# Chunks of 16, 16, 14 and 10 gathered slots, with part of the slot sums on TensorE, in the last stage of a fused layer

### What does this kernel compute?

```python
src = jnp.concatenate([edge_index[0], loops])
dst = jnp.concatenate([edge_index[1], loops])
e = jax.nn.leaky_relu(a_src[src] + a_dst[dst], negative_slope=0.2)
e_max = jax.ops.segment_max(e, dst, num_segments=M)
ee = jnp.exp(e - e_max[dst])
denom = jax.ops.segment_sum(ee, dst, num_segments=M)
alpha = ee / (denom[dst] + 1e-16)
msg = h[src] * alpha[:, :, None]
agg = jax.ops.segment_sum(msg, dst, num_segments=M).reshape(M, HEADS * NUM_EXPERTS) + b_gat
scores = _layernorm(agg, ln_gamma, ln_beta).reshape(M, HEADS, NUM_EXPERTS).mean(1)
topk_s, topk_i = jax.lax.top_k(scores, TOP_K)
w = jax.nn.softmax(topk_s, axis=-1)
for ei in range(NUM_EXPERTS):
    g = jnp.where(topk_i == ei, w, 0.0).sum(-1)
    hh = jax.nn.gelu(x @ W1[ei] + b1[ei], approximate=False)
    out = out + g[..., None] * (hh @ W2[ei] + b2[ei])
```

### What was edited?

The chunks are 16, 16, 14 and 10 slots. VectorE multiplies first, and for heads 0 and 1 it no longer sums over the slots: TensorE does, with one product by the identity for each slot, accumulated in PSUM (128 columns, float32, read with a stride of one chunk), and VectorE adds the result to the accumulator one chunk later, or after the loop for the last chunk. In TensorE's order the sums of chunks 0 and 1 stand behind expert steps 5 and 6, those of chunks 2 and 3 behind the last one. ScalarE writes the exponentials over the weights in SBUF instead of into PSUM. It does steps 2 and 3 ahead of the exponentials of chunk 0, steps 4 and 5 behind them, and steps 6 and 7 behind those of chunk 1.

```diff
--- before.py
+++ after.py
@@ -36,13 +36,16 @@
 TPQ = NT // OMQ
 DVE_TAPS = [5, 4] + [3] * (NT - 2)
 NPO = T // P
-W_AT = (0, 14, 28, 42, W)
+W_AT = (0, 16, 32, 46, W)
+PE_HEADS = 2
 WCH = len(W_AT) - 1
 COUNT_AT, BASE_AT, TABLE_AT = (4, 7), 9, 13
 HATS_AT = (2, 5, 8)
 WC_MAX = max(b - a for a, b in zip(W_AT, W_AT[1:]))
 POOL_NODES = 5
-EARLY, MIDDLE = 2, 5
+EARLY, MIDDLE = 2, 4
+HIDDEN_AFTER = ((4, 5), (6, 7), (), ())
+SUMS_AFTER = (5, 6)
 HEADS, EXP = 4, 4
 HE = HEADS * EXP
 ROW = HE + HEADS
@@ -285,8 +288,8 @@
         def chunk_products(wc):
             return prod[:, 0:HE * NPO * wc].rearrange("p (h x j w) -> p h x j w", h=HEADS, x=EXP, j=NPO)
 
-        def chunk_exp(wc):
-            return banks(2, 2)[:, 0:HEADS * NPO * wc].rearrange("p (h j w) -> p h j w", h=HEADS, j=NPO)
+        def chunk_sums(c):
+            return ps[:, 2 + c % 2, 0:PE_HEADS * EXP * NPO]
 
         def chunk_rows(wc):
             return nb_t[:, 0:ROW * wc].rearrange("p (r w) -> p r w", r=ROW)
@@ -348,7 +351,7 @@
             own_ready base_psum base_read pay_ready ell_psum idx_ready left_psum left_count left_known
             ell_read look_read b_psum b_made c_psum bx_ready bx_put da_ready scan_ready c_ready g_ready g_used da_zero yg_ready
             fold_in fold_const fold_psum fold_ready rest_t_psum rest_t_ready b2_ready t2_psum stats2 t2_ready v_ready vt_psum vt_ready h_psum h_ready tab_out last_in nb_in0 nb_in1 nb_in2 nb_in3 e_in exp_ready
-            hid_psum hid_ready eo_psum eo_read gate_ready
+            prod_ready sums_done hid_psum hid_ready eo_psum eo_read gate_ready
             left_step pause_step left_idx_ready left_row_in left_out left_in left_e left_exp late_ready out_ready out2_ready out_done""".split()
         s = {n: sem(n) for n in names}
         block = ctx.enter_context(nc.Block())
@@ -893,6 +896,15 @@
                                   start=False, stop=True, skip_group_check=True)
                 m.then_inc(s["eo_psum"], 1)
 
+            def slot_sums(c):
+
+                wc = W_AT[c + 1] - W_AT[c]
+                slots = prod[:, 0:PE_HEADS * EXP * NPO * wc].rearrange("p (q w) -> p q w", w=wc)
+                pe.wait_ge(s["prod_ready"], c + 1)
+                for w in range(wc):
+                    m = pe.matmul(chunk_sums(c), ident[:], slots[:, :, w], start=(w == 0), stop=(w == wc - 1))
+                m.then_inc(s["sums_done"], 1)
+
             pe.wait_ge(s["b2_ready"], 1)
             pe.wait_ge(s["vt_ready"], 2)
             pe.wait_ge(s["t2_ready"], 3)
@@ -906,7 +918,11 @@
                 m.then_inc(s["hid_psum"], 1)
                 if n:
                     expert_out(n - 1)
+                if n in SUMS_AFTER:
+                    slot_sums(SUMS_AFTER.index(n))
             expert_out(2 * EXP - 1)
+            for c in range(len(SUMS_AFTER), WCH):
+                slot_sums(c)
 
 
         @block.scalar
@@ -1127,9 +1143,9 @@
                 act.wait_ge(s["e_in"], c + 2)
                 f(g1[:], g1[:], ACT.Exp).then_inc(s["exp_ready"], 1)
                 e_w = chunk_weights(W_AT[c + 1] - W_AT[c])
-                f(chunk_exp(W_AT[c + 1] - W_AT[c]), e_w, ACT.Exp).then_inc(s["exp_ready"], 1)
-                if MIDDLE + c < 2 * EXP:
-                    hidden(MIDDLE + c)
+                f(e_w, e_w, ACT.Exp).then_inc(s["exp_ready"], 1)
+                for n in HIDDEN_AFTER[c]:
+                    hidden(n)
             act.wait_ge(s["ln_var"], 10)
             f(gs[:, 4, :], gs[:, 3, :], ACT.Sqrt).then_inc(s["ln_std"], 1)
             act.wait_ge(s["ln_var"], 11)
@@ -1712,10 +1728,16 @@
                         at = r * LEFT_ROUND + c * LEFT_COLUMN + 4
                         left_edges(r * 8 + c, c, at)
 
+            def add_sums(c):
+
+                v.wait_ge(s["sums_done"], c + 1)
+                k(tt(acc[:, 0:PE_HEADS], acc[:, 0:PE_HEADS],
+                     chunk_sums(c).rearrange("p (h x j) -> p h x j", h=PE_HEADS, x=EXP), ALU.add))
+
             for c in range(WCH):
 
                 ww, wc = slice(W_AT[c], W_AT[c + 1]), W_AT[c + 1] - W_AT[c]
-                e_w, p_w, x_w, n_w = chunk_weights(wc), chunk_products(wc), chunk_exp(wc), chunk_rows(wc)
+                e_w, p_w, n_w = chunk_weights(wc), chunk_products(wc), chunk_rows(wc)
                 v.wait_ge(s[f"nb_in{c}"], 16 * wc)
                 k(v.tensor_copy(n_w, nb[:, ww, :].rearrange("p w r -> p r w")))
                 k(tt(e_w, a_e[:, :, :, ww], bc(n_w[:, HE:ROW], 2, NPO), ALU.add))
@@ -1728,16 +1750,22 @@
                 tt(flat(e_w), flat(e_w), bc(mc2, 2, wc), ALU.subtract).then_inc(s["e_in"], 1)
                 v.wait_ge(s["exp_ready"], 2 * c + 3)
                 k.go(tt(den[:], den[:], g1[:], ALU.mult))
+                if c:
+                    add_sums(c - 1)
                 k(tt(acc[:], acc[:], bc(g1[:], 2, EXP), ALU.mult))
                 v.wait_ge(s["exp_ready"], 2 * c + 4)
-                k(v.tensor_reduce(out=mx[:], in_=x_w, axis=AX, op=ALU.add))
+                for h in range(HEADS):
+                    m = tt(p_w[:, h], bc(e_w[:, h], 1, EXP), bc(n_w[:, EXP * h:EXP * h + EXP], 2, NPO), ALU.mult)
+                    if h == PE_HEADS - 1:
+                        m.then_inc(s["prod_ready"], 1)
+                    else:
+                        k.go(m)
+                k.wait()
+                k(v.tensor_reduce(out=mx[:], in_=e_w, axis=AX, op=ALU.add))
                 k.go(tt(den[:], den[:], mx[:], ALU.add))
-                for h in range(HEADS):
-
-                    k.go(tt(p_w[:, h], bc(x_w[:, h], 1, EXP), bc(n_w[:, EXP * h:EXP * h + EXP], 2, NPO), ALU.mult))
-                k.wait()
-                k(v.tensor_reduce(out=g4[:], in_=p_w, axis=AX, op=ALU.add))
-                k(tt(acc[:], acc[:], g4[:], ALU.add))
+                k(v.tensor_reduce(out=g4[:, PE_HEADS:HEADS], in_=p_w[:, PE_HEADS:HEADS], axis=AX, op=ALU.add))
+                k(tt(acc[:, PE_HEADS:HEADS], acc[:, PE_HEADS:HEADS], g4[:, PE_HEADS:HEADS], ALU.add))
+            add_sums(WCH - 1)
 
             k(ts(den[:], den[:], 1e-16, None, ALU.add))
             k(v.reciprocal(den[:], den[:]))
```

### Where does the old version spend its time?

How to read it: one execution, slowest core, us unless ns; L and a number is a source line. 1 busy time by engine, 2 the same in 40 slices (tenths; PEclk the granted TensorE clock), 3 DMA queues, 4 the chain that set the end, 5 groups by cost and what they waited for, 6 DMA issues and landing times.

```text
span 674.1 us, 7717 instructions
## 1 busy us (share of the span) xinstructions
PE 496.8 (74%) x2557; PEld 309.7 (46%) x2557; DVE 525.7 (78%) x831; ACT 320.0 (47%) x380; POOL 346.3 (51%) x198
## 2 busy tenths in 40 slices
PE   2659989997984968785877888888788978963200
PEld 2148869786874863331322333333233564742200
DVE  4999797995698340677688899989989657389997
ACT  1432313414340326878677687677777504332210
POOL 5152152553242000256678889789979707777203
PEclk9855688886895887995999999999999975555555
DMA  7410000000000010000000000000000000011000
GB/s 200 107 23 0 1 1 2 2 10 1 1 9 0 9 27 17 1 0 0 0 0 0 1 0 0 0 1 0 0 0 0 2 10 8 9 8 8 4 0 31
DMA packets 17968, 8.34 MB, mean 12 GB/s; under 512 B 14832, under 2 KB 17168, under 8 KB 17680
## 3 DMA queue, kind: packets, MB, share of 16 engines
q1 hardware_dynamic: 16144, 7.35, 4.0%
q0 software_dynamic: 1792, 0.58, 1.5%
HBM read 6.67 MB, written 1.25 MB: 12 GB/s over the span
## 4 chain that ended last, share of the span: by engine, by line
PE 35%; DVE 33%; ACT 11%; issue 11%; POOL 7%; DMA 1%; ACTq 0%; POOLq 0%; DVEq 0%; SPq 0%
PE ps L639 8%; POOL arena L530 6%; PE ps L802 5%; DVE arena L1549 4%; PE ps L680 3%; DVE arena L1328 3%; DVE ps L1539 3%; PE ps L661 2%; DVE arena L1737 2%; DVE g L1739 2%; PE ps L892 2%; PE ps L624 2%; ACT arena L1062 2%; PE ps L905 2%; PE ps L735 1%
## 5 line engine op out<-in xcount | busy, mean ns | idle before, releaser
L530 POOL TENSOR_TENSOR arena<-arena 128x1024 f32<-128x1024 f32 x64 | 150.2, 2358 | 38.1 <-PE ps L802 13.3
L1549 DVE TENSOR_TENSOR_SCAN arena<-arena,ps 128x1024 f32<-128x1024 f32 x64 | 144.6, 2280 | 15.3 <-ACT arena L1062 11.1
L802 PE MATMUL ps<-arena,ident 128*128 128x512 f32 x256 | 122.5, 605 | 16.0 <-POOL arena L530 15.7
L495 POOL TENSOR_TENSOR arena<-arena 128x1536 f32<-128x1536 f32 (+2 forms) x16 | 64.3, 4024 | 113.8 <-DVE arena L1232 58.4
L639 PE MATMUL ps<-arena 128*128 128x64 f32 x576 | 83.1, 316 | 12.6 <-DVE x_tok L1260 12.6
L639 PEld LDWEIGHTS ps<-arena 128*128 128x128 f32 x576 | 82.3, 232 | 13.2 <-issue 13.1
L1069 ACT ACTIVATE arena<-ps 128x1024 f32<-128x1024 f32 x64 | 65.2, 1018 | 29.1 <-POOL arena L530 23.5
L802 PEld LDWEIGHTS ps<-arena,ident 128*128 128x128 f32 x256 | 46.9, 191 | 68.6 <-issue 36.7
L568 POOL DMA_INDIRECT arena<-node_rows,src_idx x56 | 55.9, 998 | 37.1 <-DMA node_rows<-hrow 20.3
L1062 ACT ACTIVATE arena<-arena,neg_a 128x1020 f32<-128x1020 f32 x64 | 72.9, 1139 | 0.6 <-DVE arena L1531 0.4
L795 PE MATMUL ps<-arena,sel 96*128 96x512 bf16 x160 | 50.1, 395 | 29.3 <-ACT arena L1069 12.0
(11 more groups left out here) (343 smaller groups left out, 780.3 us busy)
## 6 DMA issues: line engine op xcount, KB each, us to landing
arena<-dram_edges SPq DMA_DIRECT2D x2, 1024.0 KB, 8.7
arena<-dram_x SPq DMA_DIRECT2D x2, 512.0 KB, 4.9
arena<-node_rows,src_idx POOLq DMA_INDIRECT x56, 2.8
x_tok<-dram_x SPq DMA_DIRECT2D x1, 512.0 KB, 11.0
res_scratch<-x_tok SPq DMA_DIRECT2D x4, 128.0 KB, 2.0
arena<-res_scratch SPq DMA_DIRECT2D x1, 512.0 KB, 3.3
w<-dram_w SPq DMA_DIRECT2D x3, 128.0 KB, 2.6
arena<-dram_f_conv_w SPq DMA_DIRECT2D x1, 256.0 KB, 11.2
```

Source lines behind the costliest of these rows:

```text
L495: g.tensor_tensor(s_buf[i % 2][:, kk], wy[:, i, kk].unsqueeze(3).to_broadcast([P, nk, HEIGHT, WIDTH]), wx[:, i, kk].unsqueeze(2).to_broadc ...
L530: g.tensor_tensor(gg[r % 2], hh[r % 2], cs[r % 2], ALU.mult).then_inc(s["g_ready"], 1)
L802: m = pe.matmul(ps[:, 4 + q, :], ident[:], gg[e][:, 512 * q:512 * q + 512], start=False, stop=True, skip_group_check=True)
L1549: v.tensor_tensor_scan(o, x0, x1, 0.0, ALU.mult, ALU.add).then_inc(s["scan_ready"], 1)
```

### What were the times without the change?

| | |
|---|---|
| median of 3 executions | 674.17 us (674.03 to 675.77) |
| the profiled execution, its own time | 675.92 us |
| its span | 674.1 us |
| VectorE starts chunks 0, 1, 2, 3 at | 576.5, 602.0, 618.8, 635.5 us |
| ScalarE's exponentials of chunk 0 | 591.1 to 592.2 us |
| ScalarE's two copies of the first half's outputs | 587.8 to 589.8 us |
| VectorE is through the last chunk at | 652.3 us |
| granted TensorE clock from 560 us on | 0.50 |

### Faster or slower?

New time over old: 0.9957, so close to no change.

The changed kernel takes 671.34 us (median of 20 executions, 668.35 to 672.77), the kernel before 674.02 us (20 executions, 669.73 to 676.59). The ratio is 0.9957, with a 95% interval of 0.9941 to 0.9972: faster by 0.4%, or 2.7 us, where 5.8 us were forecast.

The account below looks back on a forecast made before the run. VectorE was taken to bound the last part until GpSimd's gathers became the limit. Accumulation to 645.1 us, 0.5 exposed and a 0.3 add gave 645.9 against 652.3: 6.4 us gained, less hand-overs, so 668.4 us, range 665.5 to 673.0.

Parts of the forecast that it names:

- the 6.4 us that the forecast added up: Last part of the kernel: accumulation ends at 645.9 us against 652.3, a gain of 6.4 us before some hand-overs.
- The wait for the exponentials of chunk 0 goes.: VectorE's 9 us wait in chunk 0: exponentials placed ahead of step 4 and two copies start once scores are ready.
- The reduces over the slots halve, 7.5 us in all.: VectorE's reduce in each chunk: 3.89 us halves, saving about 1.9 us each, 7.5 us in all.
- TensorE's sums cost 0.47 us a slot, the last ones are exposed by 0.5 us.: TensorE's new sums: 7.6 us for 16 slots, 4.7 us for the last 10; 0.5 us stays exposed at the end.
- The feared queue: Step 7 behind chunk 1's sums: at 0.64 us a slot chunk 2's exponentials come 3.4 us late, time about 673 us.
- The rival in which strided reads cost 0.9 us a slot: TensorE's strided reads make every sum late, giving 687 us; strongest way to slower, an outcome given 0.05.
- From the start of chunk 2, the third, to the end of the accumulation 27.6 us.: Last two chunks: from 618.3 us, 14 slots take about 14.8 us and 10 about 12; exposed sum and add end at 645.9.
- GpSimd's gathers become the limit.: Slots usable 2.9 us after issue limit the gain: 579.0 us for chunk 0, 600.2 for chunk 1, 618.3 for chunk 2.
- The step that missed: Slot 45's gather: usable for chunk 2 at 618.3 us, only 0.5 us before the old start.

### Why the prediction had the direction right and the gain twice too large

The main cause of what was measured: the change has two effects of opposite sign. It takes work and a wait off VectorE, and it holds up GpSimd's gathers, because ScalarE now leaves the exponentials in SBUF and the products therefore read both inputs from SBUF. VectorE soon waits for gathered slots, so the second effect takes back about half of the first: the last slot of the third chunk is issued 3.5 us later, of the 6.4 us that the forecast added up. The cleanest test is on the kernel before: with only ScalarE's activations placed anew it took 671.31 us, and with the exponentials in SBUF besides 675.06 us, with gathers of 1.7 us beside the products where they had been 0.95. And the other way round: the changed kernel with the gathered rows of each chunk in PSUM instead of SBUF took 668.78 us, 5.6 us less than before (ratio 0.9915, 0.9898 to 0.9932), where the change itself gave 2.7 us (0.9957, 0.9941 to 0.9972). That run frees the first add of each chunk of its second SBUF input too, so its gathers are even earlier than before the change: the last slot of the third chunk is issued 57.4 us after the first gather, against 58.7 us before and 62.2 us with the change. Some 1.3 us of its gain are thus more than an undoing.

Point by point:

- *The wait for the exponentials of chunk 0 goes.* Right. The 9 us of waiting became 0.3 us.
- *The reduces over the slots halve, 7.5 us in all.* Right: the four took 15.5 us before and 8.05 us after (2.28, 2.28, 2.01 and 1.48 us).
- *TensorE's sums cost 0.47 us a slot, the last ones are exposed by 0.5 us.* Right within 6% for the cost: 7.18 us for 16 slots (7.6 forecast) and 4.92 for the last 10 (4.7), exposed by 0.78 us. In part this is luck: the price of 0.23 us a record was read from products of 64 and 84 columns at granted clocks of 0.50 and 0.74 and taken to hold for 128; the products of 64 columns then ran in 0.12 us where the clock was 1.00, and the sums did not. The working has two slips that hardly count: 16 times 0.47 us is 7.5 us, and 4.7 us of sums against 4.5 us of VectorE's work leave 0.2 us exposed, not 0.5. The feared queue (expert step 7 stands behind the sums of chunk 1 on TensorE and could delay the exponentials of chunk 2) did not arise: the GELU of step 7 ended at 620.2 us and the scores of chunk 2 were ready at 627.1 us. The rival in which strided reads cost 0.9 us a slot, to 687 us, is refuted by the same rows.
- *From the start of chunk 2, the third, to the end of the accumulation 27.6 us.* Right: 621.29 to 648.98, 27.7 us.
- *GpSimd's gathers become the limit.* Right as a step, and its number is the one that was wrong. The forecast took the issue times of the kernel before as they stood, slot 45 (the last of chunk 2) at 58.7 us after slot 0 and usable 2.9 us later. Measured: issued at 62.2 us, usable 3.5 us later, so chunk 2 started 4.1 us late. Of that 3.5 us are gathers held up and 0.6 us the longer way from issue to use. Two gathers of 1.97 us beside the products make 2.1 of the 3.5 us; most of the rest lies beside the first add and the leaky ReLU, which had two SBUF inputs before as well. With the same chunk sizes and placement, but the exponentials in PSUM and all sums on VectorE, slot 45 was issued at 59.1 us, so 3.1 us of the 3.5 came with the exponentials and the sums; and the sums as such do not hold it up, as it came at 57.4 us with them where the rows lay in PSUM. The sum's gain of 6.4 us less 4.1 is 2.3 us, and the traces have 2.2 (117.5 - 115.3 us from slot 0 to the end).
- *The step that missed* is thus the term that had slot 45 usable at 618.3 us, 61.7 us after slot 0, where it measured 65.7 us; it counted the moving of the exponentials as free.
What each part is worth. From the first gather to the end the kernel before needs 117.5 us, the placement of the activations alone 114.4, placement and chunk sizes 114.7, the whole change 115.3, and the whole change without the placement 115.0. So the parts do not add up: the placement gives 3.1 us where the products leave the gathers alone, and little or nothing on top of the sums (672.57 us without it, 671.34 with it, with intervals that overlap), since there VectorE waits for late slots whatever it does before. Built in together with the exponentials in SBUF, TensorE's sums give nothing (114.7 to 115.3 us). With the rows in PSUM the way is 111.4 us: of the 3.3 us less than 114.7, half is the earlier start of chunk 2, to which the place of the rows contributes, and 1.6 us, from that start to the end (51.6 to 50.0 us), are the sums' own. No run had the rows in PSUM and all sums on VectorE, so the sums' share of the first half is open. Differences of 0.3 us come from single profiled executions and are not more than a sign that nothing is there.

What stays open: at which point of its life a gather needs the second input's path. The long ones end some 0.8 us after the end of a VectorE instruction (the one of 1.97 us at 612.51, the product beside it at 611.69), but no run tested it. Nor did a run test why the time from issue to use grew from 2.9 us to between 3.5 and 4.1 us for the slots that chunks 2 and 3 wait for; it did so too where the gathers were not held up.

### What carries over to other kernels?

When a change moves an operand between PSUM and SBUF, look at what GpSimd does meanwhile: here the VectorE products with their second input in SBUF took the same time themselves (4.12 us against 4.08) and lengthened gathers beside them from 0.94 to between 1.7 and 2.0 us. When another engine's issue rate is about to become the limit, its times in the old trace are only valid if the work beside it keeps its form; compare the duration of single instructions beside each kind of neighbour. Where two parts of a change end in the same wait, each alone can show most of the gain, as here (671.31 us with the placement alone, 672.57 without it, 671.34 with both), so they are undone one at a time before a part is credited.

### What did the runs show of the hardware that was not expected?

TensorE's slot sums hardly followed its clock here, while the products of the expert outputs did. The changed kernel by stretches: the sums of chunk 0, the expert outputs of steps 6 and 7, and the sums of the last chunk (us, busy times with counts, granted clock, DMA share, GB/s):

```profile
593.60:600.60 7.00, 7.00 (x33) 6.37 (x32) 0.93 (x3) 0.00 (x0) 5.17 (x7) 1.00 0.12 7
618.90:622.60 3.70, 3.70 (x34) 3.65 (x32) 1.28 (x2) 2.40 (x2) 2.87 (x3) 1.00 0.18 8
643.70:648.60 4.90, 4.88 (x20) 4.56 (x20) 4.11 (x6) 0.00 (x0) 0.00 (x0) 0.50 0.00 0
```

At the granted clock of 1.00 (2.4 GHz) a record of the sums took 0.22 us and at 0.50 (1.2 GHz) 0.25 us; a record of the expert outputs took 0.12 us at 1.00, and at 0.50, in the kernel before, 0.23 us (16 in 3.67 us). The sums read their moving operand with a stride of one chunk; whether that is what bounds them was not tried. The clock itself differed too: it was 0.50 throughout from 560 us on before, and 1.00 in the first two of these stretches after. Those two stretches lie ahead of or beside chunk 2's wait for its slots, and the last sums, which are exposed by 0.78 us, ran at 0.50; so the higher clock is not seen to have shortened the end.
